# The dense rows of a graph network's first 100 groups: behind two sorts, or woven into them

**Profile.** One profiled execution on the slowest core, in us unless ns is written; L12 is line 12 of the kernel. 1 busy time (PEld: TensorE's weight loads), 2 busy tenths in 40 slices (PEclk: granted clock), 3 DMA queues, 4 the chain that ended last, 5 costly groups with the idle time before them and its releaser, 6 DMA issues. The chain is left out here.

```text
span 4304.6 us, 69590 instructions
## 1 busy us (share of the span) xinstructions
PE 3498.2 (81%) x17711; PEld 3039.0 (71%) x17711; DVE 2235.1 (52%) x5155; ACT 1481.9 (34%) x3543; POOL 2336.9 (54%) x2386
## 2 busy tenths in 40 slices
PE   0110199998999999998899998999989999788980
PEld 0100088887888888887788887888868888677870
DVE  9788766666667676765111111111146767455650
ACT  2330156664444444433122221222213333355550
POOL 0002000004777777774677766777757777566556
PEclk5555599999999999999999999999989999899995
DMA  0002056665777777675799997999969999799994
GB/s 17 0 0 50 0 196 231 229 228 187 210 213 211 208 212 209 207 208 173 242 315 315 317 304 227 315 317 314 317 209 317 319 317 315 279 346 351 356 345 158
DMA packets 513867, 999.18 MB, mean 232 GB/s; under 512 B 75078, under 2 KB 256418, under 8 KB 507470
## 3 DMA queue, kind: packets, MB, share of 16 engines
q1 hardware_dynamic: 372238, 598.95, 40.8%
q0 software_dynamic: 113856, 298.15, 24.0%
q10 hardware_dynamic: 27648, 100.68, 6.2%
HBM read 595.99 MB, written 413.78 MB: 235 GB/s over the span
## 5 line engine op out<-in xcount | busy, mean ns | idle before, releaser
L512 POOL DMA_INDIRECT got<-r_dram,index x1176 | 1155.0, 982 | 370.5 <-issue 272.5
L731 PE MATMUL bank<-wk,own 128*128 128x256 f32 x4704 | 1213.4, 380 | 5.8 <-DVE seam_res L1450 3.4
L731 PEld LDWEIGHTS bank<-wk,own 128*128 128x128 f32 x4704 | 895.6, 191 | 133.9 <-issue 10.5
L898 ACT COPY res<-bank 128x512 f32<-128x512 f32 x784 | 460.0, 587 | 1394.8 <-PE bank L734 1147.8
L512 POOL DMA_INDIRECT got<-in_x_dram,index x392 | 380.6, 971 | 734.9 <-PE bank L676 651.9
L734 PE MATMUL bank<-got,eq 128*128 128x256 f32 x2352 | 704.5, 381 | 26.0 <-DMA got<-r_dram,index 25.7
L654 PE MATMUL bank<-wk,dxt 128*128 128x256 f32 x3136 | 716.7, 382 | 0.0
L1352 DVE TENSOR_TENSOR eq<-seg_bc,segcol 128x512 f32<-128x512 uint8 x294 | 203.1, 691 | 963.3 <-DMA seg_bc<-seg_dram 507.2
L654 PEld LDWEIGHTS bank<-wk,dxt 128*128 128x128 f32 x3136 | 586.4, 192 | 73.3
L734 PEld LDWEIGHTS bank<-got,eq 128*128 128x128 f32 x2352 | 445.9, 191 | 94.5 <-DMA got<-r_dram,index 25.5
L512 POOL DMA_INDIRECT own<-in_x_dram,index x392 | 390.6, 996 | 121.6 <-issue 119.2
(11 more groups left out here) (250 smaller groups left out, 3337.2 us busy)
## 6 DMA issues: line engine op xcount, KB each, us to landing
r_dram<-res SPq DMA_DIRECT2D x588, 256.0 KB, 4.5
own<-x1t_dram SPq DMA_DIRECT2D x588, 256.0 KB
dx<-in_x_dram SPq DMA_DIRECT2D x100, 512.0 KB, 4.2
out_dram<-dy SPq DMA_DIRECT2D x100, 512.0 KB, 2.9
x1t_dram<-x1t SPq DMA_DIRECT2D x196, 256.0 KB, 3.2
y_dram<-x SPq DMA_DIRECT2D x196, 256.0 KB
dx<-in_x_dram ACTq DMA_DIRECT2D x96, 512.0 KB, 7.7
out_dram<-dy ACTq DMA_DIRECT2D x96, 512.0 KB, 6.5
```

Of the source, the lines that this page charges most:

```text
L512: gp.indirect_dma_start(dst, None, table, bass.IndirectOffsetOnAxis(index[:, field, t:t + 1], 0)).then_inc(s, 16)
L731: pe.matmul(o, own[:, j, c * P:(c + 1) * P], wk[:, 3 - s, c, :], start=(c == 0), stop=False)
L898: act.copy(dst[:, 2 * q:2 * q + 2, :].rearrange("p g d -> p (g d)"), bank[b][:, :]).then_inc(w, 1)
```

**Timings so far.**

| what | value |
|---|---|
| time, median of 3 runs (lowest to highest) | 4300.73 us (4296.44 to 4308.12) |
| profiled execution, its own time / its span | 4306.58 / 4304.6 us |
| busy TensorE | 3498.2 us (81%) |
| busy VectorE | 2235.1 us (52%) |
| busy ScalarE | 1481.9 us (34%) |
| busy GpSimd | 2336.9 us (54%) |
| mean granted TensorE clock | 0.912 of full |

**Task.**

```python
edge_index = stack([src, dst])
h = x @ W.T + b                                      # layer 0
x = layernorm(x + segment_sum(h[dst], src))          # sum over the edges of each source node
zs = [x]                                             # layer 1
for _ in range(3):                                   # A acts along the edges in both directions
    z = zs[-1]
    y = zeros.at[dst].add(z[src])
    zs.append(y.at[src].add(z[dst]))
x = layernorm(x + sum(zs[k] @ weights[k] for k in range(4)))
```

**Patch.** The functions for dense rows move ahead of the sorts, and a generator `woven` puts marks into the list of the sorting network's events: "rows" (a tick for one group, at each transposing turn and after about two steps of the sort) and "copies" (one step later). Every engine walks the same list. In the tick of group m TensorE turns group m + 1 and multiplies group m; VectorE finishes the scale of m - 2, takes the product's statistics of m - 1 and the row statistics of m + 1; ScalarE scales group m - 2 at "rows", and at "copies" copies the turned rows of m + 1 and takes the root of m - 1. Groups that find no place in the two sorts run behind them. Loads and stores of the dense rows start ahead of the first sort. One table (`dest_x`) is turned behind the second sort and not before it, because it loses its PSUM bank. TensorE's first edge stage now also waits for the last dense group and for the index tables.

```diff
@@ -159,7 +159,7 @@
-        dstat_x = sb("dstat_x", [P, 2, 4, 3])
+        dstat_x = sb("dstat_x", [P, DX, 4, 3])
@@ -297,13 +297,42 @@
                     yield "flip", k, two
 
         def did_v(kind, two):
-            return {"step": 5 if two else 2, "flip": 1, "turn": 0}[kind]
+            return {"step": 5 if two else 2, "flip": 1, "turn": 0}.get(kind, 0)
+
+        def took(kind, two):
+
+            return {"step": 2.6 if two else 1.0, "flip": 0.4, "turn": 0.0}[kind]
+
+        def woven(single_below, first, until, space):
+
+
+            events = list(network(single_below))
+            m, since, late = first, 0.0, None
+            for at, (kind, arg, two) in enumerate(events):
+                yield kind, arg, two
+                since += took(kind, two)
+                room = 0.0
+                for k, _, t in events[at + 1:]:
+                    if k == "turn":
+                        break
+                    room += took(k, t)
+                if late is not None and kind != "flip":
+                    yield "copies", late, False
+                    late = None
+                if late is None and m < until and (kind == "turn" or since >= space and room > 5.0):
+                    yield "rows", m, False
+                    late, since, m = m, 0.0, m + 1
+            if late is not None:
+                yield "copies", late, False
 
         moves = sum(kind != "flip" for kind, _, _ in network())
         sort_out, sort_spare = ((sort_a, sort_b), (sort_b, sort_a))[moves % 2]
         pair_in = sort_spare
         pair_out = (sort_spare, sort_out)[moves % 2]
         PACK_V = 9
+        SPACE_1, SPACE_2 = 3.0, 3.0
+        NA_1 = sum(kind == "rows" for kind, _, _ in woven(0, 0, NA, SPACE_1))
+        NA_2 = NA_1 + sum(kind == "rows" for kind, _, _ in woven(LOGN, NA_1, NA, SPACE_2))
         SORT_V = PACK_V + sum(did_v(kind, two) for kind, _, two in network())
         PAIR_V = sum(did_v(kind, two) for kind, _, two in network(LOGN))
 
@@ -342,9 +371,19 @@
...
+            def dense_rows_for(m):
+                if m + DX < NA:
+                    load_dense(sp, m + DX)
+                if m >= 2:
+                    store_dense(sp, m - 2)
+
+            for m in range(DX):
+                load_dense(sp, m)
             sp.wait_ge(guard_set, 1)
             sp.dma_start(keys_dram[0:P].rearrange("(a f) -> a f", a=1), kbefore[0:1, 0:P]).then_inc(keys_out, 16)
             sp.dma_start(keys_dram[P + NSORT:].rearrange("(a f) -> a f", a=1), kbefore[0:1, 0:P]).then_inc(keys_out, 16)
+            for m in range(NA_1):
+                dense_rows_for(m)
             sp.wait_ge(keys_done, 1)
...
-            for m in range(DX):
-                load_dense(sp, m)
-            for m in range(NA):
-                store_dense(sp, m)
-                if m + DX < NA:
-                    load_dense(sp, m + DX)
+            for m in range(NA_1, NA):
+                dense_rows_for(m)
+            store_dense(sp, NA - 2)
+            store_dense(sp, NA - 1)
 
             def segments(gb, i):
                 if isinstance(gb, int) and gb == 0:
@@ -588,48 +625,6 @@
-            nv, buf, other = PACK_V, sort_a, sort_b
-            for kind, _, two in network():
...
+            def dense_tick(m):
+                if m + 1 < NA:
+                    dense_turn(m + 1, False)
+                dense_mul(m)
+
+            dense_turn(0, True)
+            pe.wait_ge(w_ready, 1)
+            nv, buf, other = PACK_V, sort_a, sort_b
+            for kind, arg, two in woven(0, 0, NA, SPACE_1):
+                if kind == "rows":
+                    dense_tick(arg)
+                if kind in ("rows", "copies"):
+                    continue
+                if kind == "turn":
+                    pe.wait_ge(sort_v, nv)
...
+            pe.wait_ge(facts_done, 1)
+
+            pe.wait_ge(dxt_copied, 2 * min(NA_1, NA - 1) + 2)
+            for n, t in enumerate((sort_out[:, 0, :], flag_x, sort_spare[:, 1, :], partner_x)):
+                for a in range(A):
+                    mm = pe.transpose(bank[n][:, a * P:(a + 1) * P], t[:, a * P:(a + 1) * P], ident[:, :])
+            mm.then_inc(facts_turned, 1)
+            pe.wait_ge(index_done, 1)
+
+            nv, buf, other, nturn = 1, pair_in, sort_out if pair_in is sort_spare else sort_spare, 0
+            for kind, arg, two in woven(LOGN, NA_1, NA, SPACE_2):
+                if kind == "rows":
+                    dense_tick(arg)
+                if kind in ("rows", "copies"):
+                    continue
...
+            pe.wait_ge(pair_copied, nturn + 16)
+            pe.matmul(bank[0][:, 0:1], ident[:, P // 2:P // 2 + 1].to_broadcast([P, P]), start_x[:, 0:1],
+                      start=True, stop=True).then_inc(split_got, 1)
+            pe.wait_ge(starts_set, 1)
+            for n, t in enumerate((start_x, dest_x)):
+                for a in range(A):
+                    mm = pe.transpose(bank[n][:, a * P:(a + 1) * P], t[:, a * P:(a + 1) * P], ident[:, :])
+            mm.then_inc(starts_turned, 1)
+            for m in range(NA_2, NA):
+                dense_tick(m)
+
...
-            pe.wait_ge(w_ready, 1)
-            dense(0, NA)
+
+            pe.wait_ge(dapplied, 2 * NA)
+            pe.wait_ge(starts_done, 1)
 
             def gather_sums(i, q):
 
@@ -811,8 +872,48 @@
...
+            def dense_tick(kind, m):
+                if kind == "rows":
+                    if m >= 2:
+                        dense_apply(m - 2)
+                else:
+                    if m + 1 < NA:
+                        dense_copy(m + 1)
+                    if m >= 1:
+                        dense_root(m - 1)
+
+            dense_copy(0)
             nv, nturn, ncopy, buf, other = PACK_V, 0, 0, sort_a, sort_b
-            for kind, _, two in network():
+            for kind, arg, two in woven(0, 0, NA, SPACE_1):
+                if kind in ("rows", "copies"):
+                    dense_tick(kind, arg)
+                    continue
...
@@ -829,7 +930,10 @@
                     buf, other = other, buf
 
             nv, nturn, ncopy, buf, other = 1, 0, 0, pair_in, sort_out if pair_in is sort_spare else sort_spare
-            for kind, _, two in network(LOGN):
+            for kind, arg, two in woven(LOGN, NA_1, NA, SPACE_2):
+                if kind in ("rows", "copies"):
+                    dense_tick(kind, arg)
+                    continue
                 if kind == "turn":
                     nturn += 1
...
+            for m in range(NA_2, NA):
+                dense_tick("rows", m)
+                dense_tick("copies", m)
+            dense_apply(NA - 2)
+            dense_root(NA - 1)
+            dense_apply(NA - 1)
...
-            dense(0, NA)
-
@@ -1062,9 +1146,53 @@
...
+            def dense_x(m):
+                ve.wait_ge(dx_in[m % DX], 16 * (m // DX + 1))
+                if m >= DX:
+                    ve.wait_ge(dvar_done, m - DX + 1)
+                for v in range(2):
+                    ins = ve.bn_stats(dstat_x[:, m % DX, 2 * v:2 * v + 2, :].rearrange("p g s -> p (g s)"),
+                                      dx[:, m % DX, 2 * v:2 * v + 2, :].rearrange("p g d -> p d g"))
+                ins.then_inc(dx_seen, 1)
+
...
+            def dense_tick(m):
+                if m >= 2:
+                    dense_scale(m - 2)
+                if m >= 1:
+                    dense_z(m - 1)
+                if m + 1 < NA:
+                    dense_x(m + 1)
+                if m >= 1:
+                    dense_var(m - 1)
+
+            dense_x(0)
             ncopy, nstep, buf, other = 0, 0, sort_a, sort_b
             keys_at = sv.n
-            for kind, arg, two in network():
+            for kind, arg, two in woven(0, 0, NA, SPACE_1):
+                if kind == "rows":
+                    dense_tick(arg)
+                if kind in ("rows", "copies"):
+                    continue
                 if kind != "turn":
                     ve.wait_ge(sort_v, keys_at)
                 if kind == "turn":
@@ -1226,7 +1354,6 @@
 
...
-            ve.tensor_copy(tiles(index[:, DEST, :]), by_tile(4))
...
@@ -1261,7 +1388,11 @@
 
             ncopy, nstep, buf, other = 0, 0, pair_in, sort_out if pair_in is sort_spare else sort_spare
             keys_at, merging = kv.n, False
-            for kind, arg, two in network(LOGN):
+            for kind, arg, two in woven(LOGN, NA_1, NA, SPACE_2):
+                if kind == "rows":
+                    dense_tick(arg)
+                if kind in ("rows", "copies"):
+                    continue
                 if two and not merging:
                     merging = True
                     kv.did(ve.tensor_scalar(buf[:, 1, :], zeros[:, :], upper[:, 0:1], None, ALU.add))
@@ -1304,32 +1435,16 @@
             ve.wait_ge(starts_turned, 1)
-            ve.tensor_copy(tiles(index[:, START, :]), by_tile(0)).then_inc(starts_done, 1)
-
-
-            def dense_x(m):
```

(114 more changed lines are left out.)

**Outcome.** New time over old: 0.9433, so faster.

The change makes the kernel faster: 4056.21 us (4052.5 to 4062.35) against 4299.42 us, a ratio of 0.9433 with a 95% interval of 0.9413 to 0.9452. That is 243 us less; the forecast was 4110 us, 190 us less, with 4060 us as the lower end of its range. The profiled execution has a span of 4057.6 us, and a mean granted clock of 0.948 in place of 0.912.

A forecast was written before the change was run, and what follows sets the result against it. The forecast took TensorE to bound the dense stage and VectorE the sorts. Its terms, -457 + 310 - 60 = -207 us, with 15 us given back, led to 4110 us, between 4060 and 4190.

The forecast's parts named there:

- The stage that goes: Dense stage behind the sorts, paced by TensorE: all 100 groups find a place in the sorts, removing 457 us.
- What is added on VectorE: In the sorts: VectorE's share of a group, 2.94 us, with issue an estimated 3.1 us, adds 310 us in all.
- Idle time that is filled: VectorE idles 46 us in the first sort and 30 us in the second, mostly at turns; 60 us counted as filled.
- 15 us given back for turns in TensorE's queue and a lower clock: In the sorts: 15 us lost to turns queued behind a tick on TensorE and to stretches at the lower clock.
- The clock as the danger: TensorE in the sorts: expected to rise from 0.50; if it stays, 100 groups take some 900 us, time about 4400 us.

**Why the forecast had the direction and missed the size.**

The main cause of the measured outcome: a stage that TensorE paced, 469 us from the end of the second sort to the start of the edge stage, has gone into two sorts that VectorE paces, and VectorE's share of it made the sorts only 220 us longer. With everything kept but the weaving, the kernel took 4271.68 us; with the weaving 4056.21 us. So 215 us come from the weaving. The other parts of the change, without it, bring 30 us: some 16 of them are waits for loads that the dense stage no longer has, and the rest is not explained.

A tick below is the work of one group that is put between two steps of a sort; a turn is a transpose on TensorE.

**The stage that goes (457 us): right.** All 100 groups found a place in the sorts, and from the end of the sorts to the edge stage there are now 12 us, 457 us less than before.

**What is added on VectorE (310 us): this step failed.** The forecast took VectorE's busy time in the dense stage, 2.94 us a group, added 0.16 us of issue cost, and so set 3.1 us a tick. The trace after shows 2.53 us, 253 us for all, 57 us less: 16 us of issue cost that isn't there, and 41 us by which the busy time was too high a price. In the dense stage each statistic of a product stood behind a wait and showed its whole length of 0.70 us. Between sort steps most have no wait in front, start before the instruction ahead has ended, and stand 0.60 us apart. The rows for this lay in the trace before: two statistics of rows, without a wait, took 1.22 us from start to start, 0.61 us each, and in most steps of the sorts the instructions lasted 0.41 us and started 0.34 us apart. With one of the statistics left out of 96 ticks the kernel took 4009.77 us, 46 us less, where 96 distances of 0.60 us are 58 and 96 lengths 66: VectorE's stream does reach the end, at the price of its starts less some new waits.

**Idle time that is filled (60 us): right for the waits it meant.** Of the 75.1 us for which VectorE had waited for ScalarE's copies behind a turn, 12.4 us are left, so 62.7 us were filled.

**15 us given back for turns in TensorE's queue and a lower clock: too low, and for other waits.** New waits of VectorE came to 30.8 us: 17.7 us for products, 11.4 us for a step's copy that stands behind the scalings in ScalarE's queue, 1.7 us for a root. How much of that comes from the lower clock, no run shows.

Together the forecast had the sorts growing by 310 - 60 + 15 = 265 us, and they grew by 253 - 62.7 + 30.8 = 221 us. These 44 us are most of the 54 by which the time lay below the forecast; that they aren't 60 is luck, since 16 us of new waits that weren't foreseen made up for part of the price of a tick. Some 6 to 10 us of the gain lie behind the start of the edge stage. That stretch takes 3292.5 us before, 3282.6 after and 3285.3 without the weaving, in one profiled execution each; the runs of before spread over 12 us, and what makes the difference stays open.

**The clock as the danger: it rose, as was expected.** The granted clock in the first sort went from 0.50 to 0.94 once TensorE had work in it. With half of the products left out it was 0.86 and not 0.98 in the same 100 us, and the kernel took 4041.48 us, 15 us less: TensorE doesn't pace the sorts. What the whole products would cost with the clock at its lower level no run shows.

**What the forecast didn't see: the whole gain hangs on the order in a tick.** With the products of a group ahead of the next group's turn, the kernel took 4320.99 us. ScalarE then waits 401.2 us for turned rows (4.5 us with the turn first), the step's copy and the root stand behind that wait in its queue, and VectorE waits 286.5 us for them, where it waited 13.1.

**What to carry to other kernels.**

When a stage goes into one that another engine paces, its price is that engine's share of it, in distances from start to start where nothing waits, not in lengths taken from a stage where each instruction waited; take the distance from a place in the trace where that engine has no wait. Count the waits that it fills and those that come anew apart. Then walk the queues of the other engines in order: an instruction that the pacing engine needs must not stand behind one that waits for long, and the order of two pieces of work on an engine with slack can be worth the whole gain (here 265 us against 243).

**What the runs showed of the hardware.**

On VectorE two 128x512 statistics without a wait between them stand 0.60 us apart (0.61 in the dense stage of before) and last 0.68 to 0.70; two 128x256 operations of the sort stand 0.34 us apart and last 0.41 to 0.45 in most steps. TensorE's granted clock was 0.94 in the woven first sort, where products alternate with waits and it was busy for 224.06 of 285 us, 0.50 in the same stretch of before with 27.54 us, and 0.53 between the sorts of after with 6.59 us in 50.
